# Reordering the start of a four-stage kernel: in_proj loaded first, the Wv·Wo fold split around B and C, the weight rounding moved behind the second scan state

## The edit

- in_proj is the first load, before the context, with a semaphore of its own; scaling the taps waits for it and for conv_w alone.
- TensorE does 8 idle transposes between turning the context and turning the taps.
- The first two of eight pairs of the fold are computed ahead of B and C and copied ahead of the logarithms; the other six follow B and C, and their copies the logarithms. The load of the Exp table comes behind the copies.
- The scales of weight 1 come ahead of the copy of wdT.
- The magic of weight 0 is made with the two others, behind the second state; GpSimd's half steps start two states later, so that four and not two of them follow the last state.
- Two semaphores of the last stage become one that counts to 2.

```diff
@@ sync
+            sp.dma_start(ipw[:], in_proj_w.rearrange("(t p) c -> p t c", p=P)).then_inc(ld_ip, 16)
             sp.dma_start(ctx_sb[:], ctx.rearrange("b (h p) c -> p (b h) c", p=P)).then_inc(ld_ctx, 16)
-            sp.dma_start(ipw[:], in_proj_w.rearrange("(t p) c -> p t c", p=P)).then_inc(ld_proj, 16)
@@ gpsimd
                 side_drive(n)
                 if n == 2:
                     pool.wait_ge(w_magic_ready, 3)
-                half_step(n)
-            for k in range(NS, 3 * 6):
+                if n >= 2:
+                    half_step(n - 2)
+            for k in range(NS - 2, 3 * 6):
                 half_step(k)
@@ tensor
-            for _ in range(WARM):
-                pe.transpose(bank[:, 6, 0:P], ident[:], ident[:])
+            def keep_busy(turns):
+                for _ in range(turns):
+                    pe.transpose(bank[:, 6, 0:P], ident[:], ident[:])
+
+            keep_busy(WARM)
             pe.wait_ge(ld_ctx, 16)
...
+            keep_busy(WARM // 2)
             for et in range(ET):
                 pe.wait_ge(ip_scaled, et + 1)
...
-            pe.wait_ge(ld_proj, 48)
+            pe.wait_ge(ld_proj, 32)
...
-            pe.wait_ge(wvT_ready, 2)
+            pe.wait_ge(wvT_ready, NH // 4)
+            pe.wait_ge(ld_wo, 16)
+
+            def fold_outer(pairs):
+                for j in pairs:
+                    wait_from(pe, wvo_ready, j - 1)
+                    for h in (2 * j, 2 * j + 1):
+                        last = pe.matmul(bank[:, 2 + j % 2, h % 2 * DM:(h % 2 + 1) * DM], wvT[:, h, :], wo_sb[:, h, :],
+                                         start=True, stop=True)
+                    last.then_inc(wvo_psum, 1)
+
+            fold_outer(range(2))
             for h in range(2):
                 for et in range(ET):
                     last = pe.matmul(bank[0:4 * NS, h, :], xpT_bc[:, et].rearrange("p a b -> p (a b)"),
...
-            for h in range(NH):
...
+            fold_outer(range(2, NH // 2))
@@ scalar
+            def outer_in(pairs):
+                for j in pairs:
+                    act.wait_ge(wvo_psum, j + 1)
+                    act.copy(wvo[:, 2 * j:2 * j + 2, :].rearrange("p h d -> p (h d)"),
+                             bank[:, 2 + j % 2, :]).then_inc(wvo_ready, 1)
+
+            outer_in(range(2))
             for et in range(ET):
                 act.wait_ge(sp_w_ready, et + 1)
                 act.activation(delta[:, et, :], sp_w[:, et, :], ACT.Ln).then_inc(sp_ln_ready, 1)
+            outer_in(range(2, NH // 2))
             act.activation(table_out[:], table_in[:], ACT.Exp)
-            for j in range(NH // 2):
...
@@ vector
-            dve.wait_ge(ld_proj, 48)
+            dve.wait_ge(ld_ip, 16)
             dve.wait_ge(ld_conv, 16)
...
             layer_norm_shift(1)
+            weight_scales(1)
             dve.wait_ge(wd_psum, 1)
             dve.tensor_copy(wdT.rearrange("p t e -> p (t e)"), bank[:, 0, :]).then_inc(wd_ready, 1)
-            weight_scales(1)
             weight_scales(2)
...
-            weight_magic(0)
...
             states(0, True)
-            for m in range(1, 3):
+            for m in range(3):
                 weight_magic(m)
```

More of the change, by code:

```diff
@@ L272, in flamingo_program @@
         bc_psum, wd_psum, wd_ready, bc_ready = sem("bc_psum"), sem("wd_psum"), sem("wd_ready"), sem("bc_ready")
-        ld_gains = sem("ld_gains")
+        ld_gains, ld_ip = sem("ld_gains"), sem("ld_ip")
         dpre_psum, sp_abs, sp_exp_ready, sp_w_ready, sp_ln_ready = (sem("dpre_psum"), sem("sp_abs"), sem("sp_exp_ready"),
@@ L319, in flamingo_program @@
             sem("xf_ready"), sem("xfT_psum"), sem("xfT_ready"), sem("logits_psum"), sem("top_ready"), sem("exps_ready"))
-        chosen_ready, place_psum, place_ready, columns_ready, numbers_psum = (
-            sem("chosen_ready"), sem("place_psum"), sem("place_ready"), sem("columns_ready"), sem("numbers_psum"))
+        chosen_ready, place_psum, place_ready, columns_numbers = (
+            sem("chosen_ready"), sem("place_psum"), sem("place_ready"), sem("columns_numbers"))
         weights_ready, hot_ready, list_psum, list_ready = (
@@ L651, in _ @@
             last.then_inc(bc_psum, 1)
-            pe.wait_ge(ld_wo, 16)
-            pe.wait_ge(wvT_ready, NH // 4)
-            for h in range(NH):
[L656 to L661, removed]
+            fold_outer(range(2, NH // 2))
             def spread(n, which):
@@ L1039, in _ @@
             pe.wait_ge(weights_ready, 2)
-            pe.wait_ge(columns_ready, 1)
+            pe.wait_ge(columns_numbers, 1)
             for n_e in range(AHEAD):
@@ L1093, in _ @@
                 act.activation(delta[:, et, :], sp_w[:, et, :], ACT.Ln).then_inc(sp_ln_ready, 1)
+            outer_in(range(2, NH // 2))
             act.activation(table_out[:], table_in[:], ACT.Exp)
-            for j in range(NH // 2):
-                act.wait_ge(wvo_psum, j + 1)
-                act.copy(wvo[:, 2 * j:2 * j + 2, :].rearrange("p h d -> p (h d)"), bank[:, 2 + j % 2, :]).then_inc(wvo_ready, 1)
             act.wait_ge(tables_set, A_SET)
@@ L1331, in _ @@
                 last = act.copy(listed[:, :, :, c], token_i[:, c, :].unsqueeze(2).to_broadcast([P, NT, NE]))
-            last.then_inc(columns_ready, 1)
+            last.then_inc(columns_numbers, 1)
             act.wait_ge(resid3_ready, NT)
-            act.copy(bank[:, 7, 0:CAP], place_no[:]).then_inc(numbers_psum, 1)
+            act.copy(bank[:, 7, 0:CAP], place_no[:]).then_inc(columns_numbers, 1)
             normalise_tiles(1, range(EARLY, NT))
@@ L1850, in _ @@
             dve.wait_ge(place_ready, 2)
-            dve.wait_ge(numbers_psum, 1)
+            dve.wait_ge(columns_numbers, 2)
             def mark_places(n_e, m):
```

## The computation

```python
x = x + tanh(g_xattn[0]) * mamba(ctx, layernorm(x), ...)     # B=4, L=256
x = x + tanh(g_ffn[0])   * mx_ffn(layernorm(x), w_gate, w_up, w_down)
x = x + tanh(g_xattn[1]) * cross_attention(layernorm(x), ctx, Wq, Wk, Wv, Wo, gq, gk)
x = x + tanh(g_ffn[1])   * moe(layernorm(x), ...)            # 64 experts, top 8

def mamba(hidden, z, in_proj_w, conv_w, conv_b, x_proj_w, dt_proj_w, dt_proj_b, A_log, D):
    u = silu(causal_conv4(in_proj_w @ hidden) + conv_b)      # 256 channels
    dt, Bm, Cm = split(x_proj_w @ u)                         # 8, 16, 16 rows
    delta = softplus(dt_proj_w @ dt + dt_proj_b)
    # 16 states: state = state*exp(delta*A) + delta*u*B;  y += state*C
    return (y + D * u) * silu(z)

def mx_linear(x, w):            # blocks of 32 share an exponent; w is rounded
    return q_act(x) @ q_w(w).T  # to a 1-bit mantissa, scaled by a power of two
```

## Where the time went without the edit

| | |
|---|---|
| median of 3 runs | 827.37 us (823.08 to 831.77) |
| the profiled execution | 832.85 us, span 831.0 us |
| TensorE / VectorE / ScalarE / GpSimd busy | 77% / 74% / 53% / 45% of the span |
| granted TensorE clock, whole span | 0.894 |
| granted clock, 0 to 20 / 20 to 40 / 40 to 60 / 60 to 83 / 83 to 104 us | 0.83 / 1.00 / 0.91 / 0.82 / 0.63 |
| VectorE busy in the same stretches | 9.60 / 17.11 / 16.02 / 22.83 / 18.89 us |
| share of 16 DMA engines, 0 to 20 / 20 to 40 us | 0.92 / 0.32 |

### One profiled run, no edit

How to read it: one execution, slowest core, us unless ns; L and a number is a source line. 1 busy time by engine, 2 the same in 40 slices (tenths; PEclk the granted TensorE clock), 3 DMA queues, 4 the chain that set the end, 5 groups by cost and what they waited for, 6 DMA issues and landing times.

```text
span 831.0 us, 12720 instructions
## 1 busy us (share of the span) xinstructions
PE 639.3 (77%) x3788; PEld 468.5 (56%) x3788; DVE 614.5 (74%) x1169; ACT 437.9 (53%) x935; POOL 377.4 (45%) x285
## 2 busy tenths in 40 slices
PE   8975767876478876899999999998367767776660
PEld 4441222222334435679899899988356656666550
DVE  4889899998899998599787887887886444555100
ACT  1561243244578774787777777876334333333330
POOL 2423446456068885511001010000058888778772
PEclk8988688789699997999999999999669997999985
DMA  9200000002300000000000000010628777877754
GB/s 308 81 0 0 0 1 0 0 0 77 135 1 0 0 1 1 1 0 2 2 1 2 1 0 0 0 40 2 177 69 197 174 173 154 179 171 160 172 87 71
DMA packets 48955, 50.68 MB, mean 61 GB/s; under 512 B 6690, under 2 KB 45970, under 8 KB 48274
## 3 DMA queue, kind: packets, MB, share of 16 engines
q1 hardware_dynamic: 34752, 33.37, 12.9%
q0 software_dynamic: 12432, 16.74, 11.5%
q10 hardware_dynamic: 1730, 0.07, 0.1%
HBM read 39.59 MB, written 12.71 MB: 63 GB/s over the span
## 4 chain that ended last, share of the span: by engine, by line
PE 38%; DVE 24%; issue 15%; DMA 10%; POOL 7%; ACT 4%; DVEq 0%; ACTq 0%; POOLq 0%
PE bank L686 5%; PE bank L854 5%; PE bank L837 5%; DMA xe<-row_table,token_idx 4%; PE bank L876 4%; PE bank L890 4%; DMA out<-ye,token_idx 3%; POOL xe L564 3%; PE bank L864 2%; DVE k_ms L1595 2%; PE bank L1014 2%; PE bank L618 2%; DVE scan_mem L1499 2%; POOL out L568 2%; DMA other_sums<-ye,token_idx 2%
## 5 line engine op out<-in xcount | busy, mean ns | idle before, releaser
L550 POOL TENSOR_TENSOR q_rstd<-q_ms,neg_half 128x4 f32<-128x4 f32 x32 | 34.5, 1088 | 164.8 <-ACT prob L1239 151.9
L686 PE MATMUL bank<-scan_mem,ident 128*128 128x512 f32 x128 | 79.9, 758 | 34.1 <-DVE scan_mem L1499 34.1
L1872 DVE TENSOR_TENSOR act_h<-act_g,bank 96x128 f32<-96x128 f32 x64 | 18.1, 283 | 101.0 <-ACT act_g L1349 100.9
L564 POOL DMA_INDIRECT xe<-row_table,token_idx x64 | 63.2, 987 | 38.1 <-DVE token_idx L1867 19.2
L1856 DVE TENSOR_TENSOR one_hot<-bank,place 128x1024 bf16<-128x1024 f32 x64 | 77.0, 1216 | 1.1 <-issue 0.6
L487 POOL TENSOR_TENSOR scan_mem<-scan_mem,silu_z 128x1024 f32<-128x1024 f32 x16 | 37.9, 2367 | 81.1 <-ACT silu_z L1109 43.3
L1003 PE MATMUL bank<-ident,xe 128*128 128x128 f32 x128 | 34.0, 351 | 49.2 <-DMA xe<-row_table,token_idx 49.1
L1239 ACT ACTIVATE prob<-bank,s_shift,q_rstd 128x256 f32<-128x256 f32 x128 | 71.7, 569 | 0.1
L686 PEld LDWEIGHTS bank<-scan_mem,ident 128*128 128x128 f32 x128 | 26.0, 224 | 69.1 <-DVE scan_mem L1499 41.7
L1344 ACT COPY xeT<-bank 128x256 f32<-128x256 f32 x64 | 23.8, 372 | 77.9 <-PE bank L1003 77.1
L1109 ACT COPY silu_z<-bank 128x1024 f32<-128x1024 f32 x16 | 16.2, 1012 | 89.3 <-PE bank L667 89.2
(11 more groups left out here) (257 smaller groups left out, 2005.3 us busy)
## 6 DMA issues: line engine op xcount, KB each, us to landing
gate_w<-in_L_ffn_gate_proj SPq DMA_DIRECT2D x16, 384.0 KB, 3.7
up_w<-in_L_ffn_up_proj SPq DMA_DIRECT2D x16, 384.0 KB, 4.4
down_w<-in_L_ffn_down_proj SPq DMA_DIRECT2D x16, 384.0 KB, 4.5
scan_mem<-in_L_xattn_Wo SPq DMA_DIRECT2D x1, 2048.0 KB, 15.7
w_mem<-in_L_xattn_Wq SPq DMA_DIRECT2D x1, 2048.0 KB, 12.4
resid<-in_x SPq DMA_DIRECT2D x1, 1024.0 KB, 7.8
w_mem<-in_L_ffn_w_gate SPq DMA_DIRECT2D x1, 1024.0 KB, 11.0
w_mem<-in_L_ffn_w_up SPq DMA_DIRECT2D x1, 1024.0 KB, 12.6
```

Of the source, the lines that this page charges most:

```text
L564: pool.indirect_dma_start(xe[:, n_e % RING, :], None, row_table, bass.IndirectOffsetOnAxis(token_idx[:, n_e:n_e + 1], 0)).then_inc(ld_xe[n ...
L686: last = pe.matmul(bank[:, 4 + 2 * et + h, :], ident[:], read[:, par, et, h * HALF:(h + 1) * HALF], start=False, stop=end, skip_group_chec ...
```

## Timing with the edit

Faster: a run takes 0.73% less time than it did.

The changed kernel takes 821.57 us (median of 22 runs, 815.78 to 826.38), beside 826.81 us for the kernel before (22 runs, 821.79 to 832.76). The ratio is 0.9927, with a 95% interval of 0.9905 to 0.9949: 0.7% faster. The profiled execution of the changed kernel took 826.38 us, span 824.7; it is the slowest of the 22, and the profiled one of the kernel before (832.85 us) was slower than all 22 beside it.

A forecast was written before the change was run, and what follows sets the result against it. The change acts on the first 90 us, where TensorE leads until the scan starts at 55.7 us and VectorE after it. Terms -3 - 2 - 2 + 3.7 + 0.5 = -2.8 us give 824.5 us, range 817 to 831.

The forecast's parts named there:

- the 2.8 us of the sum: Whole kernel: start -3, fold -2, rounding -2 + 3.7 + 0.5, a gain of 2.8 us, giving 824.5 us.
- its largest term, the start: Up to the first convolutions: earlier taps and TensorE kept busy together gain 3 us.
- a clock that the idle transposes would hold: First convolution, 9.34 us against 7.03 for the second: keeping TensorE busy brings back most of 2.3 us.
- The first term: Start: with in_proj first, taps are ready before TensorE has turned the context; first convolution about 0.8 us earlier.
- the wait of 2.96 us: Fold, TensorE before the remaining six pairs: earlier copies remove the wait for ScalarE; about 2 us gained.
- The rounding: GpSimd's half steps and VectorE's magic passes: 2 us gained, 3.7 us and perhaps 0.5 us lost.
- 2 us gained in the first state: First state's 4.43 us scan overlapped GpSimd's first half step, which moves away; the next scan took 2.26.
- 3.7 us lost in VectorE's stop: First weight's three passes move from VectorE slack into the scan, unhidden: three times 1.22 us lost.
- 0.5 us for half steps of the rounding: Behind the last state: two half steps move there and delay the third weight, perhaps 0.5 us lost.
- The strongest way to slower: Scan and end: VectorE's longer stop half-clocks TensorE for more states, late half steps collide; without the clock's 2.3 us, 832 us.

## Afterwards

### Why the prediction was right on the size of the time, and which steps missed

The forecast was 824.5 us with a range of 817 to 831, "within 1%" the likeliest, a small gain. The time is 821.57 us and the gain 0.7%, 5.2 us by the medians and about twice the 2.8 us of the sum. That the sum came this near is in part luck: its largest term, the start, came true for another reason than the two it gave.

**The main cause of the gain is one wait.** Before, the scaling of the in_proj taps waited for a semaphore that also counted two loads that it does not use; the last of these landed at 8.3 us. With in_proj on a semaphore of its own and nothing else changed, in_proj had landed at 5.63 us, the first convolution started at 8.85 us in place of 12.07 and took 7.09 us in place of 9.41, and the third scan state started at 77.72 us in place of 82.51. The whole change gives 77.74 us. All its other parts together come to nothing at that point: against the semaphore alone, the reordered start with its idle transposes is 1.1 us later (0.4 us in the earliest of three profiles with that start), the stretch from the second convolution to the first state 2.6 us shorter, the first state 2.1 us shorter, and VectorE's stop for the weight rounding, between the second and the third state, 3.65 us longer. This rests on the trace. The times agree with it but would not show it alone: the ratio to the kernel before is 0.9938 (0.9894 to 0.9981) with the semaphore alone and 0.9927 (0.9905 to 0.9949) with the whole change.

**The start was foreseen, but too small and for the wrong reason.** The prediction took 3 us: 0.8 us from an earlier convolution, by loading in_proj first, and 2.3 us from a clock that the idle transposes would hold. The second convolution came 4.44 us earlier, 2.1 us by the earlier start and 2.3 us by the clock (against a second profile of the kernel before 3.65 us, 2.1 and 1.5). The first term was mis-sized. The transposes of the taps started 0.9 us earlier, close to the 0.8; left out was that they and the small ones behind them would run at the higher clock too, and they took 1.64 us in place of 2.86 us. And neither named part carries the gain. With the context loaded first again the convolution started at 9.70 us, against 9.95 in the changed kernel, and without the idle transposes at 9.34 us; both times it took 7.09 us, at full clock. These starts lie within the spread of one start (9.21 to 9.95 us in three profiles).

**At the start the clock follows the gap.** Before, TensorE stood 2.30 us ahead of the taps and was at half clock from 12 to 16 us. In a second profile of the same kernel it stood 2.83 us; eight transposes took 1.10 us ahead of this gap and 1.97 us behind it, and the convolution took 8.60 us. In all six kernels whose taps did not wait for the unused loads (the changed one, four variants of it, and the one with the semaphore alone) the convolution took 7.09 us. The Trainium skill's page "TensorE: Matmul & The Clock Gate", section "What's actually happening", says that the engine falls to 1.2 GHz when idle and is released to 2.4 GHz by activity; the trace agrees here with 0.50 and 1.00.

**The split of the fold of Wv with Wo was worth 1.0 or 2.3 us, by what stood beside it.** The prediction had 2 us for the wait of 2.96 us ahead of the last six pairs of the fold. This wait fell to 0.67 us, and from the second convolution to the first state the changed kernel is 2.6 us shorter (30.66 in place of 33.27 us), which looks like a hit. But with the fold alone put back, only 1.0 us was lost (31.64 us). The step that failed is the path: once the fold comes early, VectorE's own work sets the start of the states, so part of the wait is worth nothing. VectorE waited 1.83 us for the fold before, 0.51 us with the fold alone put back, and not at all in the changed kernel. With the rounding alone put back, the stretch took 30.95 us, so beside the old rounding the split is worth 2.3 us. The difference is the clock: six pairs of the fold took 7.21, 7.29 and 7.21 us in the three profiles with the old fold and the old rounding, and 5.61 us in the one with the old fold and the new rounding, behind the same wait of 2.96 us. Why the clock fell in three of these and not in the fourth was not settled.

**The rounding was foreseen as a net loss, and it is one.** The prediction had 2 us gained in the first state, where a scan had met a GpSimd half step, and 3.7 us lost in VectorE's stop, which now makes the magic numbers of three weights and not two. Measured: the scan went from 4.43 to 2.29 us, and the stop from 8.60 to 13.02 us. Of the 4.4 us, 3.65 us is the third weight (13.02 against 9.37 us in the kernel with the semaphore alone). The rest is one pass that met a GpSimd instruction in every profile, and took 2.50 us in the first profile of the kernel before, 3.27 us in the second, and 3.28 us in the changed kernel. With the rounding put back in the changed kernel the third state started 1.9 us earlier. The prediction's 0.5 us for half steps of the rounding that come after the last state does not show: from the first product of y with the gate, behind the last state, to the end it is 625.3 us, against 625.0.

**The strongest way to slower did not come.** A longer stop was to leave TensorE at half clock for more of the scan. From the third state to the first y product the changed kernel took 121.64 us at a mean clock of 0.80, and two profiles of the kernel before took 123.50 us at 0.81 and 114.83 us at 0.90. Over all profiles, the four with the longer stop took 115.17 to 123.21 us in this stretch, and the four with the shorter one 114.83 to 123.50 us.

**What no step had** is the spread of this stretch. It moves by 8.7 us between two profiles of the same program, as much as their spans (831.0 and 822.4 us), and is larger than every term of the sum. So the single profiles show the terms up to the third state, but about 2 us of the 6.6 us lead at the first y product lie within this spread, and are not shown to come from the change.

### What to carry to other kernels

A semaphore shared by several loads makes each user wait for the slowest of them; give a load that stands first in a chain its own, before reordering the loads. Price such a wait with the clock that the gap takes from TensorE behind it: here 2.1 us of earlier start brought another 2.3 us (1.5 against a second profile of the kernel before). Where a program's time spreads by 10 us between runs, find the stretch that spreads, and judge a change by the moment at which the work ahead of that stretch is done.

### What was not expected of the hardware

**A VectorE instruction can stand for the whole of a GpSimd one.** In the kernel before, the first state's second scan reads two SBUF operands and began 0.08 us behind a GpSimd half step. It took 4.43 us, 2.14 us more than without one. Timelines of VectorE and GpSimd in the kernel before:

```profile
57.00 2.29 DVE L1492 TENSOR_TENSOR_SCAN scan_mem<-scan_mem,bank 128x1024 f32<-128x1024 f32 x1
...
59.44 4.43 DVE L1492 TENSOR_TENSOR_SCAN scan_mem<-scan_mem 128x1024 f32<-128x1024 f32 x1
```

```profile
57.05 2.35 POOL L487 TENSOR_TENSOR scan_mem<-scan_mem,silu_z 128x1024 f32<-128x1024 f32 x1 [22.16 <-DVE bank L1488]
59.36 2.35 POOL L465 TENSOR_TENSOR w_mem<-w_mem,w_magic 128x1024 f32<-128x1024 f32 x1
```

The other scan reads one operand from PSUM and took its 2.29 us beside a GpSimd instruction. The Trainium skill's page "SBUF — State Buffer", section "Who interferes with whom", says that the two engines share a port pair as an exclusive lock, and that a VectorE instruction with two SBUF inputs meets it; the trace agrees with 2.14 us for a GpSimd instruction of 2.35 us. A pass with one SBUF input can be held too: the pass of 3.28 us in the stop of the changed kernel, from 67.23 us, takes 1.23 us alone and began 0.34 us behind this GpSimd instruction:

```profile
66.89 2.54 POOL L487 TENSOR_TENSOR scan_mem<-scan_mem,silu_z 128x1024 f32<-128x1024 f32 x1 [9.78 <-ACT silu_z L1122]
```

**A scan state takes 7.98 to 9.91 us, and a low clock alone does not make one long.** In the kernel with the context loaded first, the state from 85.24 us took 9.91 us: TensorE was busy in all of it, at a mean granted clock of 0.57. The state ahead of it took 7.99 us at 0.50, with TensorE busy for only 2.21 us. The state behind it took 9.11 us at 0.99: VectorE was late there, and its second scan met a GpSimd half step (3.37 us in place of 2.27). Which of the states are long changes from execution to execution: from the third state to the first y product the eight profiles took 114.8 to 123.5 us, at a mean granted clock of 0.90 down to 0.79. The two ends of that range in time are two executions of the same kernel.
